# Attention stage: q loads and maximum rows issued by ScalarE instead of the sync engine

## The chip, the cores and the metric

The kernel runs as one program on one core of a Trainium2 chip. The metric is the device time of one execution in microseconds (us); less is better.

## The reference, cut to what matters

The reference takes x of 16 sequences by 1024 tokens by 256 features through four residual blocks: a gated recurrence, a feed-forward, a relative-position attention, and the same feed-forward again. The change touches the attention alone:

```python
qkv = (x @ Wqkv.T + bqkv).reshape(b, s, h, 3 * hd)      # b 16, s 1024, h 16 heads, hd 16
content = einsum('bhik,bhjk->bhij', q, k) / scale
offsets = clip(idx[None, :] - idx[:, None], -w, w) + w  # w 128
rp = einsum('bhik,rk->bhir', q, Wr) + br                # a table of 257 offsets per row
pos = take_along_axis(rp, offsets, axis=-1)
attn = softmax(content + pos, axis=-1)
out = einsum('bhij,bhjk->bhik', attn, v)
```

## The kernel before

Three functions run one after the other: `project` (recurrence, first feed-forward, and q, k, v written to DRAM), `attend`, and `finish` (residual sum, second feed-forward). `attend` works on 128 pairs: 16 sequences by 8 groups of two heads. One pair is one body of 16 steps, a step being one head and one block of 128 keys. A body overlaps four pairs: body n does the scores, exponentials and values of pair n, the row maxima of pair n+1, the position tables of pair n+2, and the outputs of pair n-1. Bodies run in a loop of three (three buffers of q, k, v and positions), with some unrolled ahead of and behind it; the loop makes 41 turns, so 123 bodies are in it. The order of every engine's work is written out by hand; engines meet at semaphores only.

The chain that makes the position matrix is long. TensorE multiplies a block of q with the offset vectors (`table`, line 1155); ScalarE copies the product out of PSUM (`take_table`, line 996); GpSimd splits it into two half-precision parts (lines 981 and 983); the sync engine (SP) writes the tables of two heads to DRAM (`write_tables`, line 908), and once that has landed reads them back with a skewed stride (`read_windows`, line 916). The read windows are added by TensorE to the maxima and the scores. There are eight such writes and eight such reads in a body, at the odd steps: a read, which waits for the write issued two steps before, and then the next write. TLAG = 2 sets that tables of pair n+2 begin at step 2 of body n.

SP issues everything else too, in this order within body n:

- step 0: a wait for the last scores of body n-1, then `load_q` for pair n+2: six DMAs (lines 882, 884 and 886, once for each head)
- step 1: a read and a write of tables
- step 3: `load_k` (six DMAs, lines 893 and 895) and `load_v` (line 899), then a read and a write
- step 4: `load_mrow` half 0 (two small DMAs, line 924): the negated row maxima, which VectorE copied out of PSUM (line 1045), become a row of q
- step 6: the store of the outputs; step 12: `load_mrow` half 1
- steps 5, 7, ... 15: a read and a write each

`table` of pair n+2 waits at step 2 (its u is 0) for all six loads of q. `scores_main` waits at step 0 for both maximum rows of its pair. ScalarE does, in each step, `take_table` and then `exp` (line 1001), and at step 2 the copy of the outputs (line 991). The scores of two steps alternate between two PSUM buffers, so `scores_main` of step s waits for the exponential of step s-2, and `table` waits until the table before it was copied.

Of the kernel before, what the change touches and what calls it, by code (L numbers as in the profile page):

```python
# [26 lines left out]
D = 256  # L27
NF = D // P
S = 1024
CH = 512  # L30
NC = S // CH
NT = CH // P
HEADS = 16
HD = D // HEADS
# [4 lines left out]
HP = 2  # L39
# [8 lines left out]
STEPS = NTI * HP  # L48
HB = 64
NSL = 3  # L50
# [4 lines left out]
TGS = 4  # L55
# [3 lines left out]
R_FAR = R_ONE + 2  # L59
R_MAX = R_FAR + 4  # L60
# [3 lines left out]
def dram(t, offset, ap):  # L64

    return bass.AP(tensor=t.tensor, offset=offset, ap=ap)
# [714 lines left out]
def attend(nc, a, scr, nb):  # L781
    npairs = nb * NPR
    LOOPS = (npairs - 2) // NSL
    with ExitStack() as ctx:
# [71 lines left out]
        @block.sync  # L856
        def _(sp):
            sp.wait_ge(blank, 3)
            sp.dma_start(ident[:], a["ident"]).then_inc(c_loaded, 16)
            for hh in range(HP):  # L860
                r = hh * HB
                sp.dma_start(sel[r + R_ONE:r + R_MAX + 1, :], a["sel"]).then_inc(c_loaded, 16)
                sp.dma_start(w32[r + R_ONE:r + R_FAR, :], a["br_pad"].unsqueeze(0).to_broadcast([2, TW])).then_inc(c_loaded, 16)
                sp.dma_start(w32[r:r + 2 * HD, :], dram(a["wr_pad"], 0, [[TW, HD], [0, 2], [1, TW]])).then_inc(c_loaded, 16)
                sp.dma_start(w32[r + 2 * HD:r + 3 * HD, :], a["wr_pad"]).then_inc(c_loaded, 16)

            sp.dma_start(dram(scr["tab"], 0, [[TR, P], [P * TR, HP * NTI], [1, P - 1]]),
                         zeros[:].unsqueeze(1).to_broadcast([P, HP * NTI, P - 1])).then_inc(zeros_written, 16)

            sp.wait_ge(wt_split, 3)  # L870
            for hh in range(HP):
                for w, r0, r1 in ((w_hi, 0, 2 * HD), (w_lo, 2 * HD, 3 * HD), (w_hi, R_ONE, R_ONE + 1), (w_lo, R_ONE + 1, R_FAR)):
                    sp.dma_start(wt[hh * HB + r0:hh * HB + r1, :], w[hh * HB + r0:hh * HB + r1, :]).then_inc(wt_loaded, 16)
            sp.wait_ge(rows_set, TGS + 6 * NSL)

            part, pair = nb * D * S, HP * HD * S

            def load_q(n, slot):

                for hh in range(HP):  # L880
                    r = hh * HB
                    sp.dma_start(qs[slot][r:r + 2 * HD, :],
                                 dram(scr["q"], n * pair + hh * S, [[HP * S, HD], [part, 2], [1, S]])).then_inc(q_loaded[slot], 16)
                    sp.dma_start(qs[slot][r + 2 * HD:r + 3 * HD, :],
                                 dram(scr["q"], n * pair + hh * S, [[HP * S, HD], [1, S]])).then_inc(q_loaded[slot], 16)
                    sp.dma_start(qs[slot][r + R_FAR:r + R_FAR + 4, :],
                                 dram(scr["far"], n * (HP * S) + hh * S, [[nb * HEADS * S, 4], [1, S]])).then_inc(q_loaded[slot], 16)

            def load_k(n, slot):
                for hh in range(HP):  # L890
                    r = hh * HB
                    for v in (LEFT, RIGHT):
                        sp.dma_start(ks[slot][r:r + 2 * HD, v, :],
                                     dram(scr["k"], n * pair + hh * S, [[HP * S, HD], [0, 2], [1, S]])).then_inc(k_loaded[slot], 16)
                    sp.dma_start(ks[slot][r + 2 * HD:r + 3 * HD, :, :],
                                 dram(scr["k"], part + n * pair + hh * S, [[HP * S, HD], [0, 2], [1, S]])).then_inc(k_loaded[slot], 16)

            def load_v(n, slot):
                sp.dma_start(vs[slot][:].rearrange("p t w -> p (t w)"),
                             dram(scr["v"], n * (P * NTI * HP * VW), [[NTI * HP * VW, P], [1, NTI * HP * VW]]))\  # L900
                  .then_inc(v_loaded[slot], 16)

            def write_tables(n, c):


                sp.wait_ge(tab_lo, n * STEPS + HP * c + HP)
                wait_pos(sp, pos_loaded[c % TGS], rounds_of(n, c) * 16)
                sp.dma_start(dram(scr["tab"], c * HP * P * TR + P - 1, [[TR, P], [P * TR, HP], [1, WW]]),
                             tab[c % TGS][:]).then_inc(tab_written[c % TGS], 16)

            def read_windows(n, slot, c):

                if isinstance(n, int) and n == 0 and c == 0:
                    sp.wait_ge(zeros_written, 16)
                sp.wait_ge(tab_written[c % TGS], rounds_of(n, c) * 16 + 16)
                sp.dma_start(pos[slot][:, c],
                             dram(scr["tab"], c * HP * P * TR + P - 1, [[TR - 1, P], [P * TR, HP], [1, WW]]))\
                  .then_inc(pos_loaded[c % TGS], 16)

            def load_mrow(n, slot, h):  # L920
                sp.wait_ge(mrow_copied, n * 2 + h + 1)
                for hh in range(HP):
                    r = hh * HB + R_MAX
                    sp.dma_start(qs[slot][r:r + 1, h * CH:(h + 1) * CH],
                                 mrow[h][hh * NT:(hh + 1) * NT, :]).then_inc(mrow_loaded[h], 16)

            def store_att(n):
                sp.wait_ge(att_done, n + 1)
                sp.dma_start(dram(scr["att"], n * (P * NTI * HP * HD), [[NTI * HP * HD, P], [1, NTI * HP * HD]]),
                             att[:].rearrange("p t w -> p (t w)")).then_inc(att_stored, 16)  # L930

            def body(n, j, gen, on):
                for s in range(STEPS):
                    if s == 0 and on[2]:
                        if on[-1]:
                            sp.wait_ge(st_ready, n * STEPS)
                        load_q(n + 2, (j + 2) % NSL)
                    if s == 3 and on[2]:
                        load_k(n + 2, (j + 2) % NSL)
                        if on[-1]:  # L940
                            sp.wait_ge(av_done, n * NTI)
                        load_v(n + 2, (j + 2) % NSL)
                    if s == 4 and on[1]:
                        load_mrow(n + 1, (j + 1) % NSL, 0)
                    if s == 6 and on[-1]:
                        store_att(n - 1)
                    if s == 12 and on[1]:
                        load_mrow(n + 1, (j + 1) % NSL, 1)
                    if s % HP == 1:
                        for back, put in ((2, read_windows), (0, write_tables)):  # L950
                            if s - back >= TLAG:
                                d, c = 2, (s - back - TLAG) // HP
                            else:
                                d, c = 1, (STEPS + s - back - TLAG) // HP
                            if on[d]:
                                if put is read_windows:
                                    read_windows(n + d, (j + d) % NSL, c)
                                else:
                                    write_tables(n + d, c)

            turns(sp, body)
            sp.wait_ge(att_stored, 16 * npairs)

# [22 lines left out]

        @block.scalar
        def _(act):
            def copy_o(n):
                act.wait_ge(av_done, n * NTI + NTI)  # L990
                act.activation(os_[:], o_bank[:], ACT.Identity).then_inc(o_copied, 1)  # L991

            def take_table(p, u):
                act.wait_ge(tab_ready, p * STEPS + u + 1)
                wait_pos(act, tab_lo, p * STEPS + u + 1 - T32)
                act.activation(tab32[u % T32][:], tab_bank[:, 0:TW], ACT.Identity).then_inc(tab_taken, 1)  # L996

            def exp(n, s):
                act.wait_ge(st_ready, n * STEPS + s + 1)
                wait_pos(act, av_done, n * NTI + s // HP + 1 - PTS // HP)  # L1000
                act.activation(pt[s % PTS][:], st[s % 2][:], ACT.Exp).then_inc(exp_done, 1)  # L1001

            def body(n, j, gen, on):
                for s in range(STEPS):
                    if s == 2 and on[-1]:
                        copy_o(n - 1)
                    if on[2 if s >= TLAG else 1]:
                        take_table(*table_of(n, s))
                    if on[0]:
                        exp(n, s)  # L1010

            turns(act, body)

# [468 lines left out]
```

## Time and profile before

| what | value |
|---|---|
| median of 3 runs | 7694.12 us (7687.57 to 7702.89) |
| profiled execution | 7705.6 us, span 7703.8 us |
| TensorE clock granted, mean | 0.853 of full speed |

The profile shows one execution. Times in its views are us from the start of the span. SPq and ACTq are the sequencers of the sync engine and of ScalarE; a DMA's row on one of them is the time in which it is issued, not that in which it lands.

### The profile page before, as it was taken

To read this page: it belongs to the slowest core of one execution; us is meant where nothing else is said; L and a number is where in the kernel's file an instruction comes from. 1 tells how busy PE (TensorE), PEld (TensorE's weight loads), DVE (VectorE), ACT (ScalarE), POOL (GpSimd) and SP (SyncE) were. 2 spreads that over 40 slices of the span, in tenths; PEclk is the share of its full clock that TensorE was granted. 3 is DMA by queue.
4 is the path that set the end of the run, shared out by engine and by line. 5 is a ranking of instruction groups with operands and counts; after the bars stand their busy time and mean duration, and the time that the engine had idled before them with its cause. 6 is when DMAs were issued, how large, how long until landed. Compare 5 with 4: busy or idle time off the path is not lost. (4 is left out here: it accounts for less than half of the span.)

```text
span 7703.8 us, 142167 instructions
## 1 busy us (share of the span) xinstructions
PE 6318.9 (82%) x44672; PEld 3048.4 (40%) x44672; DVE 4658.7 (60%) x7823; ACT 4032.1 (52%) x5618; POOL 4534.8 (59%) x4753
## 2 busy tenths in 40 slices
PE   5787877588888888888888888888888888888566
PEld 3444444233334333333333333333334333343344
DVE  6888888555555555555555554555555555454899
ACT  4555555255555555555555555555555555555333
POOL 3444444466666666666666666666666666665677
PEclk9999999778888888888888888888888888888788
DMA  1222222366566656565656565566556566565322
GB/s 53 77 67 83 67 79 71 112 193 194 189 192 197 189 192 191 189 194 189 198 185 191 192 191 191 186 193 197 191 191 197 189 198 188 187 196 159 98 91 78
DMA packets 839494, 1233.40 MB, mean 160 GB/s; under 512 B 74032, under 2 KB 784756, under 8 KB 839028
## 3 DMA queue, kind: packets, MB, share of 16 engines
q1 hardware_dynamic: 839028, 1226.00, 50.0%
q8 instruction: 437, 7.16, 0.4%
q14 instruction: 29, 0.24, 0.0%
HBM read 635.31 MB, written 589.82 MB: 159 GB/s over the span
## 5 line engine op out<-in xcount | busy, mean ns | idle before, releaser
L1071 DVE TENSOR_REDUCE at_mx_sb<-at_mx 128x1 f32<-128x512 f32 x4096 | 2670.3, 687 | 2534.9 <-PE at_mx L1144 1812.6
L981 POOL TENSOR_TENSOR at_tab<-at_tab,at_one 128x384 f16<-128x384 f32 x2048 | 1693.9, 827 | 1927.8 <-ACT at_tab L996 1927.3
L1001 ACT ACTIVATE at_p<-at_st 128x1024 f32<-128x1024 f32 x2048 | 2097.1, 1024 | 677.1 <-PE at_st L1113 581.7
L996 ACT ACTIVATE at_tab<-at_tab_bank 128x384 f32<-128x384 f32 x2048 | 1001.4, 489 | 1867.6 <-PE at_tab_bank L1155 1861.6
L983 POOL TENSOR_TENSOR at_tab<-at_tab,at_tab 128x384 f16<-128x384 f32 x2048 | 1872.3, 914 | 160.9
L1132 PE MATMUL at_mx<-at_k,at_q 54*128 54x512 f16 (+3 forms) x5376 | 1645.7, 374 | 92.6 <-DVE at_mx_sb L1071 77.9
L1104 PE MATMUL at_st<-at_q,at_k 55*128 55x512 f16 (+3 forms) x5376 | 1407.0, 366 | 195.7 <-issue 161.9
L1155 PE MATMUL at_tab_bank<-at_wt,at_q 50*128 50x384 f16 x2048 | 763.7, 373 | 541.8 <-DMA at_q<-scr_far 536.3
L1173 PE MATMUL at_o<-at_p,at_v 128*32 128x512 f32 x8192 | 1171.5, 658 | 0.2 <-ACT at_p L1001 0.2
L1113 PE MATMUL at_st<-at_ident_h,at_pos 128*128 128x128 f16 x11264 | 1122.8, 242 | 0.0
L1113 PEld LDWEIGHTS at_st<-at_ident_h,at_pos 128*128 128x128 f16 x11264 | 926.5, 111 | 115.6 <-issue 28.1
L1104 PEld LDWEIGHTS at_st<-at_q,at_k 55*128 55x128 f16 x5376 | 353.0, 98 | 1192.1 <-issue 907.8
L1144 PE MATMUL at_mx<-at_pos,at_ident_h 128*128 128x256 f16 (+2 forms) x2560 | 745.6, 330 | 0.0
L1132 PEld LDWEIGHTS at_mx<-at_k,at_q 54*128 54x128 f16 x5376 | 400.0, 97 | 541.9 <-DVE at_mx_sb L1071 483.3
L1144 PEld LDWEIGHTS at_mx<-at_pos,at_ident_h 128*128 128x128 f16 x2560 | 212.9, 101 | 692.7 <-issue 692.7
L1155 PEld LDWEIGHTS at_tab_bank<-at_wt,at_q 50*128 50x128 f16 x2048 | 210.3, 103 | 699.1 <-issue 629.0
L258 POOL TENSOR_TENSOR f_xk<-f_xk 128x1024 f16<-128x1024 f32 x64 | 149.8, 2341 | 280.7 <-ACT f_xk L249 280.7
L1173 PEld LDWEIGHTS at_o<-at_p,at_v 128*32 128x32 f32 x8192 | 187.2, 115 | 217.6 <-issue 150.4
L122 PE MATMUL fi_bank<-fi_ffn_wv,f_ka 128*128 128x256 f16 x768 | 118.5, 315 | 175.9 <-POOL f_ka L258 149.6
L291 POOL TENSOR_TENSOR f_ka<-f_kr 128x512 f32<-128x512 f32 x128 | 200.8, 1589 | 38.4 <-ACT f_kr L279 38.4
L1184 PE MATMUL at_o<-at_ident,at_os 128*128 128x68 f32 x1024 | 220.0, 384 | 0.7 <-ACT at_os L991 0.7
L1184 PEld LDWEIGHTS at_o<-at_ident,at_os 128*128 128x128 f32 x1024 | 197.2, 287 | 14.6 <-ACT at_os L991 1.6
(179 smaller groups left out, 6178.3 us busy)
## 6 DMA issues: line engine op xcount, KB each, us to landing
scr_tab<-at_tab SPq DMA_DIRECT2D x1024, 448.0 KB, 4.7
at_pos<-scr_tab SPq DMA_DIRECT2D x1024, 448.0 KB, 3.9
at_k<-scr_k SPq DMA_DIRECT2D x768, 64.0 KB, 3.2
scr_v<-pj_vp SPq DMA_DIRECT2D x32, 1024.0 KB, 5.3
at_v<-scr_v SPq DMA_DIRECT2D x128, 256.0 KB, 2.7
pj_xl<-in_x SPq DMA_DIRECT2D x32, 512.0 KB, 6.0
scr_x<-pj_xb SPq DMA_DIRECT2D x32, 512.0 KB, 3.0
at_q<-scr_q SPq DMA_DIRECT2D x256, 64.0 KB
```

The costliest lines, as they stand in the source:

```text
L981: pool.tensor_tensor(part[:, 0:TW], src[:], one[:].to_broadcast([P, TW]), ALU.mult).then_inc(tab_hi, 1)
L983: pool.tensor_tensor(part[:, LO:WW], src[:], part[:, 0:TW], ALU.subtract).then_inc(tab_lo, 1)
L996: act.activation(tab32[u % T32][:], tab_bank[:, 0:TW], ACT.Identity).then_inc(tab_taken, 1)
L1001: act.activation(pt[s % PTS][:], st[s % 2][:], ACT.Exp).then_inc(exp_done, 1)
L1071: dve.tensor_reduce(mx[i // NT][:, kh, col:col + 1], mx_bank[kh][:], AX_X, ALU.max, negate=True)\
L1104: mm = pe.matmul(st[s % 2][:, ia * P:ib * P], ks[slot][r0:r1, v, jt * P:(jt + 1) * P], qs[slot][r0:r1, ia * P:ib * P], start=(at == 0), st ...
L1113: mm = pe.matmul(st[s % 2][:, i * P:(i + 1) * P], pos[slot][:, i, hh, x + w0:x + w0 + P], ident_h[:], start=False, stop=(x == LO), skip_gr ...
L1132: mm = pe.matmul(mx_bank[kh][:, (ja - j0) * P:(jb - j0) * P], qs[slot][r0:r1, i * P:(i + 1) * P], ks[slot][r0:r1, v, ja * P:jb * P], start ...
L1144: pe.matmul(mx_bank[kh][:, (ja - kh * NT) * P:(jb - kh * NT) * P], ident_h[:], pos[slot][:, i, hh, (ja - i + 1) * P:(jb - i + 1) * P], sta ...
L1155: pe.matmul(tab_bank[:, 0:TW], qs[slot][r0:r1, i * P:(i + 1) * P], wt[r0:r1, :], start=True, stop=True)\
L1173: mm = pe.matmul(o_bank[r0:r0 + VW, :], vs[slot][:, jt, hh * VW:(hh + 1) * VW], pt[(HP * jt + hh) % PTS][:, half * CH:(half + 1) * CH], st ...
L1184: mm = pe.matmul(out[:, t], os_[:, t * P:(t + 1) * P], pick, start=True, stop=True)
```

## The change

`load_q` and `load_mrow` move word for word from the sync engine's program to ScalarE's, and their `dma_start` and `wait_ge` are ScalarE's then. `load_q` stands behind the exponential of step 0, `load_mrow` behind those of steps 5 and 13 (before: steps 4 and 12 of SP). SP keeps its wait for the scores at step 0. ScalarE waits once at its start for the buffers' constant rows. Nothing else differs: the DMAs are the same in number, shape and size.

```diff
 @@ sync engine, body
                 for s in range(STEPS):
-                    if s == 0 and on[2]:
-                        if on[-1]:
-                            sp.wait_ge(st_ready, n * STEPS)
-                        load_q(n + 2, (j + 2) % NSL)
+                    if s == 0 and on[2] and on[-1]:
+                        sp.wait_ge(st_ready, n * STEPS)
...
-                    if s == 4 and on[1]:
-                        load_mrow(n + 1, (j + 1) % NSL, 0)
                     if s == 6 and on[-1]:
                         store_att(n - 1)
-                    if s == 12 and on[1]:
-                        load_mrow(n + 1, (j + 1) % NSL, 1)
 @@ scalar engine
+            act.wait_ge(rows_set, TGS + 6 * NSL)
+            def load_q(n, slot):
+                for hh in range(HP):
+                    r = hh * HB
+                    act.dma_start(qs[slot][r:r + 2 * HD, :], dram(scr["q"], ...)).then_inc(q_loaded[slot], 16)
+                    act.dma_start(qs[slot][r + 2 * HD:r + 3 * HD, :], dram(scr["q"], ...)).then_inc(q_loaded[slot], 16)
+                    act.dma_start(qs[slot][r + R_FAR:r + R_FAR + 4, :], dram(scr["far"], ...)).then_inc(q_loaded[slot], 16)
+            def load_mrow(n, slot, h):
+                act.wait_ge(mrow_copied, n * 2 + h + 1)
+                for hh in range(HP):
+                    act.dma_start(qs[slot][r:r + 1, h * CH:(h + 1) * CH], mrow[h][...]).then_inc(mrow_loaded[h], 16)
...
                     if on[0]:
                         exp(n, s)
+                    if s == 0 and on[2]:
+                        load_q(n + 2, (j + 2) % NSL)
+                    if s in (5, 13) and on[1]:
+                        load_mrow(n + 1, (j + 1) % NSL, s // 8)
```

## Rows read from the trace of the kernel before

**Rows 1.** The page: busy time and share of each engine.

```profile
PE 6318.9 (82%) x44672; PEld 3048.4 (40%) x44672; DVE 4658.7 (60%) x7823; ACT 4032.1 (52%) x5618; POOL 4534.8 (59%) x4753
```

**Rows 2.** Who waited for whom: us in total, times, longest us.

```profile
ACT at_tab L996 <- PE at_tab_bank L1155: 1861.6, 1266, 30.6
...
PE at_tab_bank L1155 <- DMA at_q<-scr_far: 536.3, 121, 28.1
...
PE at_st L1104 <- issue: 161.9, 39, 5.8
...
PE at_st L1104 <- DMA at_q<-at_mrow: 33.5, 22, 4.4
```

**Rows 3.** The waits of the sync engine's queue.

```profile
SPq L916 <- DMA scr_tab<-at_tab: 2592.3, 865, 6.3
...
SPq L908 <- POOL at_tab L983: 347.5, 284, 3.3
```

**Rows 4.** Instructions that write q: count, ns min/median/max, first and last start.

```profile
L924 SPq DMA_DIRECT2D at_q<-at_mrow x512: 572/636/1285, 1529.2 to 7103.9; - x171
L882 SPq DMA_DIRECT2D at_q<-scr_q x256: 568/632/674, 1479.0 to 7041.8; - x128
```

**Rows 5.** DMA issues: count, KB each, median us to landing.

```profile
scr_tab<-at_tab SPq DMA_DIRECT2D x1024, 448.0 KB, 4.7
...
at_k<-scr_k SPq DMA_DIRECT2D x768, 64.0 KB, 3.2
...
at_v<-scr_v SPq DMA_DIRECT2D x128, 256.0 KB, 2.7
...
at_q<-scr_q SPq DMA_DIRECT2D x256, 64.0 KB
...
at_q<-scr_q SPq DMA_DIRECT2D x256, 32.0 KB
...
at_q<-scr_far SPq DMA_DIRECT2D x256, 8.0 KB
```

**Rows 6.** Timeline of the sync engine's queue over one body: start us, us, instruction.

```profile
3094.41 0.36 SPq L908 DMA_DIRECT2D scr_tab<-at_tab  x1
3094.99 0.67 SPq L882 DMA_DIRECT2D at_q<-scr_q  x1
...
3098.39 0.26 SPq L886 DMA_DIRECT2D at_q<-scr_far  x1
3099.09 0.40 SPq L916 DMA_DIRECT2D at_pos<-scr_tab  x1
3099.66 0.39 SPq L908 DMA_DIRECT2D scr_tab<-at_tab  x1
...
3106.38 0.39 SPq L916 DMA_DIRECT2D at_pos<-scr_tab  x1
3106.97 0.38 SPq L908 DMA_DIRECT2D scr_tab<-at_tab  x1
3107.39 1.40 SPq L924 DMA_DIRECT2D at_q<-at_mrow  x2
...
3113.10 0.36 SPq L908 DMA_DIRECT2D scr_tab<-at_tab  x1
...
3139.43 0.36 SPq L908 DMA_DIRECT2D scr_tab<-at_tab  x1
```

**Rows 7.** Timelines of ScalarE and TensorE: exponential of step 0, first table, two bodies.

```profile
3006.80 1.02 ACT L1001 ACTIVATE at_p<-at_st 128x1024 f32<-128x1024 f32 x1 [0.38 <-PE at_st L1113]
...
3012.45 0.33 PE L1155 MATMUL at_tab_bank<-at_wt,at_q 50*128 50x384 f16 x1 [1.26 <-DMA at_q<-scr_far]
...
3090.85 1.02 ACT L1001 ACTIVATE at_p<-at_st 128x1024 f32<-128x1024 f32 x1
...
3100.01 0.50 PE L1155 MATMUL at_tab_bank<-at_wt,at_q 50*128 50x384 f16 x1 [5.71 <-DMA at_q<-scr_far]
```

**Rows 8.** Line 994 (behind the exponential in ScalarE's program), window 3006.5 to 3008.

```profile
L994 ACTq ALU_OP  x1: 35/35/35, 3006.8 to 3006.8; - x1
```

More of the change, by code:

```diff
@@ L876, in _ @@
             part, pair = nb * D * S, HP * HD * S
[L878 to L887, printed above, removed]
             def load_k(n, slot):
@@ L918, in read_windows @@
                   .then_inc(pos_loaded[c % TGS], 16)
[L920 to L925, printed above, removed]
             def store_att(n):
@@ L988, in _ @@
         def _(act):
+            act.wait_ge(rows_set, TGS + 6 * NSL)
+            part, pair = nb * D * S, HP * HD * S
+            def load_q(n, slot):
+                for hh in range(HP):
+                    r = hh * HB
+                    act.dma_start(qs[slot][r:r + 2 * HD, :],
+                                 dram(scr["q"], n * pair + hh * S, [[HP * S, HD], [part, 2], [1, S]])).then_inc(q_loaded[slot], 16)
+                    act.dma_start(qs[slot][r + 2 * HD:r + 3 * HD, :],
+                                 dram(scr["q"], n * pair + hh * S, [[HP * S, HD], [1, S]])).then_inc(q_loaded[slot], 16)
+                    act.dma_start(qs[slot][r + R_FAR:r + R_FAR + 4, :],
+                                 dram(scr["far"], n * (HP * S) + hh * S, [[nb * HEADS * S, 4], [1, S]])).then_inc(q_loaded[slot], 16)
+            def load_mrow(n, slot, h):
+                act.wait_ge(mrow_copied, n * 2 + h + 1)
+                for hh in range(HP):
+                    r = hh * HB + R_MAX
+                    act.dma_start(qs[slot][r:r + 1, h * CH:(h + 1) * CH],
+                                 mrow[h][hh * NT:(hh + 1) * NT, :]).then_inc(mrow_loaded[h], 16)
             def copy_o(n):
```

## The prediction, as it stood before the run

> **What bounds the kernel now.** I read the page first. TensorE is the busiest engine, at 82% of the span, and no other passes 60% [rows 1]; so TensorE has gaps, and the next question is what ends them. The view of waits has one row that meets this change: the first table of a pair waits for the last load of q, 121 times, 536.3 us in all, 4.43 us each time [rows 2]. That is one stall in nearly every one of 128 bodies. The maximum rows, the other thing moved, cost TensorE only 33.5 us [rows 2].
>
> Why is q late? The timeline of the sync queue shows it. SP reaches its step 0 behind the others: in the body shown the exponential of step 0 starts at 3090.85, and SP issues the first load of q at 3094.99 [rows 6, 7], 4.14 us later, behind the table write at 3094.41. The last of the six is issued at 3098.39 + 0.26 = 3098.65, so the six take 3.66 us, and the table starts at 3100.01, 1.36 us behind that.
>
> Why is SP late? The queue's own waits say so: 865 of 1024 reads wait for the write before them to land, 2592.3 us, while only 284 writes wait for GpSimd's tables, 347.5 us [rows 3]. So SP is a chain of its own: write, landing (median 4.7 us [rows 5]), read, next write. In the body shown the last five links, 3113.10 to 3139.43, take 5.27 us each [rows 6], and eight times that is 42.1 us. The whole body takes 3139.43 - 3094.41 = 45.02 us on SP. The mean over all bodies comes from the starts of the q loads: (7041.8 - 1.9 - 1479.0) / 127 = 43.8 us, the 1.9 us being the distance between the heads' issues [rows 4, 6]. SP's chain sets the body; TensorE meets it at the q load and waits there.
>
> There is one relief every three bodies. TensorE stops 39 times for 4.15 us each with nothing but issue named, 161.9 us [rows 2], about once a turn of the loop; SP catches up then. In the body behind such a stop the table follows the exponential after 3012.45 - 3006.80 = 5.65 us and waits 1.26 us. In the other two of the three it looks as at 3100.01: 9.16 us, and a wait of 5.71 us [rows 7].
>
> **The change, part by part: q on ScalarE.** The profile shows no DMA issued by ScalarE, so I bound it. What the sequencer does next after an exponential is shown: its register instruction stands at 3006.8, when the exponential itself starts, not at its end at 3007.82 [rows 7, 8]. So I take the six issues to begin about 0.1 us after the exponential starts, and to take SP's 3.66 us. With 1.4 us to land, the table can start 0.1 + 3.66 + 1.4 = 5.2 us after the exponential, in every body. If the issues waited for the exponential's end it would be 6.2 us; if ScalarE's issue cost twice SP's, 8.9 us. I take 5.2, since the nearest rows are SP's for the same instructions. Over three bodies the path of TensorE then loses (5.65 - 5.2) + 2 x (9.16 - 5.2) = 8.4 us, 2.8 us a body: 43.8 becomes 41.0.
>
> What stands behind the issues on ScalarE is the table copy and the exponential of step 1, some 2.7 us later than now. GpSimd waits for that copy, and SP's write at step 1 for GpSimd. TensorE meets neither before step 3, and at step 2 it waits for q anyway; that is the cover, and were q faster, these would be the next late thing.
>
> **The maximum rows on ScalarE.** Two issues take 1.40 us together [rows 6]. They overlap the exponential (1.02 us) and leave about 0.5 us. Behind them ScalarE copies a table, and before 1266 of these copies it now stands idle 1.47 us for TensorE [rows 2]: hidden. Their wait for VectorE's copy adds nothing, since TensorE passes that same semaphore at steps 4 and 12, ahead of the scores that the exponentials of 5 and 13 need. The half issued at step 13 must land before the next step 0, two steps on; late by some tenths it would cost TensorE up to 0.5 us a body, which has cover as long as SP's chain is the longer one.
>
> **SP without both.** This decides. SP's issues of q lie inside the landing of a table write: behind the write at 3094.41 the read comes at 3099.09, 4.68 us later, which is the median landing [rows 5, 6]; q's issue had ended 0.44 us before. So taking q's issue from SP frees 0.0 to 0.2 us there. The same holds for the maximum rows: issued at 3107.39, done at 3108.79, well inside the landing. What may shrink is the links behind. The write at 3099.66 is followed by the next at 3106.97, 7.31 us, and that by one at 3113.10, 6.13 us: together 2.9 us over two plain links of 5.27. In them SP issues k and v (6 x 64 + 256 = 640 KB), right behind q (2 x (64 + 32 + 8) = 208 KB [rows 5]), whose landing reaches into them. By bytes a quarter, 0.7 us, is q's. The bounds are 0 (the bytes only move and slow another link) and 1.7 us (all links at 5.27, 42.1 instead of 43.8). I take 0.5, near the share by bytes, because the 208 KB still have to cross at some time.
>
> **The sum.** A body is the longer of two chains: TensorE's at 41.0 us and SP's at 43.8 - 0.5 = 43.3. SP's decides, and the gain is 0.5 us, not 2.8. Over the loop's 123 bodies this is 62 us. TensorE's stall does not vanish: it moves from q to the read windows at line 1132, once SP has fallen back by the slack between a read and its use. The profiled execution, 7705.6, would come to 7644; it stands 11.5 us above the median of the runs shown, so the median becomes 7694 - 62 = 7632 us.
>
> The Trainium skill speaks against more: "DMA: Bandwidth & Descriptors", section "Issuing engines are not separate DMA queues", says that whichever engine starts them, DMAs run on the same 16 engines, and that several issuers save only the time to initiate. The trace agrees that far, that the 3.66 us of issue are hidden beneath a landing; by that rule alone the sum would be 0 us on SP's chain, the second rival below.
>
> **Rivals.** *TensorE's chain becomes the bound.* If SP's links fall to 5.1 us and the links with k shrink to it, 41.0 us decide: 123 x 2.8 = 344 us, 7350 us. For it: 347.5 us of SP's waits are for GpSimd, which TensorE's stall makes late [rows 3]. Against: every plain link shown is at 5.27, without q in it. Parts of the way, 7500 to 7560, are likelier than all.
>
> *SP's chain stays as long as it is.* Landings make it, not issues, and q's bytes come back as slower landings elsewhere: 43.8 us, 7694 us, within 0.2% (15 us, about what can be told from no change).
>
> *Slower: ScalarE's issues are dear.* q is then late by ScalarE's doing, at the same table. At twice SP's cost the table comes 8.9 us behind the exponential in every body, against (5.65 + 2 x 9.16) / 3 = 8.0 now: +0.9 us a body, 7694 + 111 = 7805 us. It decides from 6.5 us for the six, 1.8 times SP's. For it: no row prices a DMA on ScalarE, and issues on SP do stretch, to 1285 ns for a maximum row against a median of 636 [rows 4]. Against: the q issues themselves have never passed 674 ns at line 882. The skill's "Perfetto Trace Analysis", section "DMA Instruction — HWDGE (DVE, Sync)", says that an issue first locks the descriptor generator for itself, so that two issuers may wait for each other; no row here shows it, and the time by it is this rival's.
>
> **Chances and range.** SP's chain a little shorter, 7632 (7560 to 7675): 0.50. A larger gain, towards 7350: 0.14. No change: 0.17. Slower: 0.19. So faster 0.64, same 0.17, slower 0.19. The range 7480 to 7725 leaves out the deep end of the larger gain (0.05) and most of the slower case (0.15).
>
> **What the profile after would show.** Right: the wait of line 1155 for q falls from 4.4 to about 1 to 2 us a body; a new or longer wait of line 1132 for the read windows; SP's waits at line 908 for GpSimd nearly gone and at line 916 longer; a body of 43.3 us. Wrong: ScalarE's DMA rows well over 632 ns; the table more than 6.2 us behind the exponential; line 908 still waiting as often, which would mean SP is not the longer chain; or a body at 41 us with no waits for read windows.

## The result, and the profile after

The changed kernel took 7744.66 us (median of 4 runs, 7736.5 to 7751.86); the kernel before took 7696.4 us (4 runs). The ratio is 1.0061, interval 1.0046 to 1.0076: slower by 0.6%, where 0.8% faster was forecast.

The profiled execution has a span of 7734.7 us, 30.9 more than before. In the views PE is TensorE, PEld its weight loads, ACT ScalarE, POOL GpSimd and SP the sync engine. The waits of the changed kernel (who waited, for what: us in total, times, longest us) answer to [rows 2]:

```profile
ACT at_tab L994 <- issue: 362.9, 122, 3.5
PE at_mx L1134 <- DMA at_pos<-scr_tab: 347.7, 290, 4.1
...
PE at_tab_bank L1157 <- DMA at_q<-scr_far: 288.6, 116, 29.5
```

The first table's wait for q fell from 536.3 to 288.6 us. In its place TensorE waits 347.7 us for the read windows. ScalarE's table copies stand 362.9 us behind its own issues of q. In the kernel before, the wait for the windows was:

```profile
PE at_mx L1132 <- DMA at_pos<-scr_tab: 6.6, 4, 2.3
```

The sync queue's own waits, answering to [rows 3]:

```profile
SPq L905 <- DMA scr_tab<-at_tab: 3401.5, 814, 6.3
...
SPq L904 <- DMA scr_tab<-at_tab: 373.7, 85, 6.4
...
SPq L897 <- POOL at_tab L959: 42.1, 81, 6.6
```

SP hardly ever waits for GpSimd's tables now, 42.1 us against 347.5. It waits for its writes to land, 3401.5 + 373.7 us. So SP runs its chain without a pause, and everyone else keeps its time. The timeline of the sync queue over most of a body (start us, us, instruction), answering to [rows 6]:

```profile
3092.91 0.36 SPq L905 DMA_DIRECT2D at_pos<-scr_tab  x1
3093.44 0.36 SPq L897 DMA_DIRECT2D scr_tab<-at_tab  x1
3097.86 0.36 SPq L905 DMA_DIRECT2D at_pos<-scr_tab  x1
3098.42 0.36 SPq L897 DMA_DIRECT2D scr_tab<-at_tab  x1
3103.30 0.36 SPq L905 DMA_DIRECT2D at_pos<-scr_tab  x1
3103.87 0.36 SPq L897 DMA_DIRECT2D scr_tab<-at_tab  x1
3108.40 0.36 SPq L905 DMA_DIRECT2D at_pos<-scr_tab  x1
...
3113.81 0.36 SPq L897 DMA_DIRECT2D scr_tab<-at_tab  x1
3114.37 1.29 SPq L882 DMA_DIRECT2D at_k<-scr_k  x2
...
3118.59 0.36 SPq L888 DMA_DIRECT2D at_v<-scr_v  x1
3119.00 0.45 SPq L905 DMA_DIRECT2D at_pos<-scr_tab  x1
3119.66 0.47 SPq L897 DMA_DIRECT2D scr_tab<-at_tab  x1
```

In the first three links shown each read comes as its write lands, 4.4 to 4.9 us behind it, and the next write 0.5 to 0.6 us behind the read. The link (the time from one table write to the next) that holds the loads of k and v, 3113.81 to 3119.66, takes 5.85 us with nothing of q on this queue.

The body's length comes from the first and last start of the 1024 table writes (the two times at the end of each row), 1023 links apart, eight links to a body. Before:

```profile
L908 SPq DMA_DIRECT2D scr_tab<-at_tab x1024: 359/360/2778, 1488.3 to 7089.5; - x171
```

After:

```profile
L897 SPq DMA_DIRECT2D scr_tab<-at_tab x1024: 359/360/2802, 1493.9 to 7120.2; - x171
```

That is 43.80 us before and 44.00 after: 0.20 us a body, 25.1 us over the 1023 links. A further 5.6 us lie ahead of the first write.

### The profile page after: what moved, and what is told of

Same layout as the page of the kernel before. It is cut to its first block and busy times, and to the rows that moved or that the text cites. A ratio compares the mean times of both kernels' runs of the same rounds, so it can differ in the third digit from the quotient of the medians.

```text
span 7734.7 us, 142622 instructions
## 1 busy us (share of the span) xinstructions
PE 6368.6 (82%) x44672; PEld 3059.9 (40%) x44672; DVE 4658.8 (60%) x7823; ACT 4042.5 (52%) x5618; POOL 4518.4 (58%) x4753
## 5 line engine op out<-in xcount | busy, mean ns | idle before, releaser
L999 ACT ACTIVATE at_p<-at_st 128x1024 f32<-128x1024 f32 x2048 | 2096.1, 1024 | 576.3 <-PE at_st L1115 492.8
L1134 PE MATMUL at_mx<-at_k,at_q 54*128 54x512 f16 (+3 forms) x5376 | 1602.8, 375 | 396.1 <-DMA at_pos<-scr_tab 347.7
L1175 PE MATMUL at_o<-at_p,at_v 128*32 128x512 f32 x8192 | 1227.8, 687 | 0.2 <-ACT at_p L999 0.2
L1157 PE MATMUL at_tab_bank<-at_wt,at_q 50*128 50x384 f16 x2048 | 759.8, 371 | 294.3 <-DMA at_q<-scr_far 288.6
L291 POOL TENSOR_TENSOR f_ka<-f_kr 128x512 f32<-128x512 f32 x128 | 173.7, 1377 | 26.3 <-ACT f_kr L279 26.3
```

The source lines that it names most:

```text
L1134: mm = pe.matmul(mx_bank[kh][:, (ja - j0) * P:(jb - j0) * P], qs[slot][r0:r1, i * P:(i + 1) * P], ks[slot][r0:r1, v, ja * P:jb * P], start ...
L1157: pe.matmul(tab_bank[:, 0:TW], qs[slot][r0:r1, i * P:(i + 1) * P], wt[r0:r1, :], start=True, stop=True)\
L1175: mm = pe.matmul(o_bank[r0:r0 + VW, :], vs[slot][:, jt, hh * VW:(hh + 1) * VW], pt[(HP * jt + hh) % PTS][:, half * CH:(half + 1) * CH], st ...
```

## The experiments

The first runs were to tell four theories apart. *A*: SP's chain of write, landing and read sets the body, so a DMA taken off SP's program changes only who waits. *C*: the time in which the DMA engines move bytes sets the links. *F*: q's bytes, now on a second queue, slow the table traffic. *B*: the maximum rows on ScalarE cost something. The letters of the later runs (D and E, G and H) are explained in what was expected of them. Each kernel was timed beside the kernel before on the same chip (medians 7706.17 and 7707.16 us, 13 runs each).

### Only q on ScalarE

The maximum rows go back to the sync engine:

```diff
 @@ the changed kernel, sync engine's body
+                    if s == 4 and on[1]:
+                        load_mrow(n + 1, (j + 1) % NSL, 0)
...
+                    if s == 12 and on[1]:
+                        load_mrow(n + 1, (j + 1) % NSL, 1)
 @@ scalar engine's body
-                    if s in (5, 13) and on[1]:
-                        load_mrow(n + 1, (j + 1) % NSL, s // 8)
```

> Only the q loads are issued by ScalarE, the maximum rows stay on the sync engine. Theory A (once q no longer waits for SP, SP's chain of table write, landing, read runs without a pause and sets the body at 44.0 us): the whole change is here, ratio 1.004 to 1.008, and writes wait for GpSimd under 60 us in all. Rival B (the maximum rows on ScalarE cost something at steps 6 and 14): ratio 0.998 to 1.002 here.

7742.77 us, ratio 1.0055 (1.0037 to 1.0073). The whole change is here, as A has it; the writes wait 62.9 us for GpSimd, a little over the 60 expected. The writes run from 1493.3 to 7120.4, 44.0 us a body. Where TensorE waits has moved again (waits of this kernel):

```profile
PE at_st L1108 <- DMA at_q<-at_mrow: 288.4, 94, 5.8
...
PE at_mx L1136 <- DMA at_pos<-scr_tab: 109.4, 91, 3.2
```

SP, late, now brings the maximum rows late as well, and TensorE waits 288.4 us for them and less for the windows: the same body, waited for at another line.

### Only the maximum rows on ScalarE

The kernel before, with `load_mrow` alone moved as in the change.

> Only the maximum rows are issued by ScalarE, q stays on the sync engine. Theory A: nothing, ratio 0.998 to 1.002, and the first table still waits some 530 us for q. Rival B: 1.004 to 1.008.

7712.54 us, ratio 1.001 (0.9999 to 1.0021). The first table still waits for q:

```profile
PE at_tab_bank L1153 <- DMA at_q<-scr_far: 575.4, 123, 28.2
```

B falls: this half of the change does nothing that can be measured.

### Reads two steps later, in both kernels

One number changes: a read waits for a write issued four steps before it instead of two. The write behind the read in SP's program is no longer held up by a landing.

```diff
 @@ sync engine's body, in the changed kernel and in the one before
-                        for back, put in ((2, read_windows), (0, write_tables)):
+                        for back, put in ((4, read_windows), (0, write_tables)):
```

In the changed kernel:

> The changed kernel, with each read of windows put two steps later (it then waits for a write issued four steps before, not two). Theory A: the landing leaves SP's chain, TensorE's chain decides, a body of 41.5 to 42.5 us, 7500 to 7600 us. Rival C (the links are set by the time in which the DMA engines move the bytes, not by the wait for a landing): a body of 44 us still, 7700 to 7760 us.

7261.22 us, ratio 0.9444 (0.9406 to 0.9483). The sync queue's waits:

```profile
SPq L897 <- POOL at_tab L959: 2731.4, 771, 10.4
...
SPq L905 <- DMA scr_tab<-at_tab: 149.1, 129, 2.7
```

In the kernel before:

> The kernel before, with each read two steps later. Theory A: SP is no longer behind at step 0, q is issued with the start of the exponential of step 0 or ahead of it, the first table follows it after 5 to 6 us instead of 7.8, a body of 41 to 42 us, 7350 to 7500 us: better than the changed kernel with the same edit or equal to it. Rival C: 7680 to 7710 us.

7128.42 us, ratio 0.9244 (0.9228 to 0.926). Its sync queue's waits, and then two links of its timeline:

```profile
SPq L908 <- POOL at_tab L983: 1855.7, 684, 5.0
...
SPq L916 <- DMA scr_tab<-at_tab: 32.0, 55, 1.3
```

```profile
3024.67 0.36 SPq L908 DMA_DIRECT2D scr_tab<-at_tab  x1
3025.08 0.46 SPq L916 DMA_DIRECT2D at_pos<-scr_tab  x1
3028.59 0.36 SPq L908 DMA_DIRECT2D scr_tab<-at_tab  x1
```

The read stands 0.41 us behind a write now, with no wait for any landing, and the write behind it waits for GpSimd. SP issues q with the start of the exponential of step 0 or ahead of it, as A had it, and the first table follows the exponential after a median of 4.9 us (over 105 bodies; 5 to 6 expected). In both kernels SP has turned from the one who is waited for into the one who waits. C falls: the same bytes move in bodies of 40.1 us (writes from 1494.4 to 6627.0) and 39.2 us (1491.8 to 6506.6). The gain passed what A had said, by 239 and 222 us beyond its lower ends, so the sizes were not understood to the full. A's sizes came from traces with a granted clock of 0.85; here it was 0.885 and 0.898, and how much of the surplus that is, no run separates. The gain is the larger one with q on SP, as A allowed. Why that is so, the last experiment asks.

### q's bytes left out

```diff
 @@ the changed kernel, load_q; TensorE then waits for the two remaining loads
+                    if isinstance(n, int) and n < NSL:
                         act.dma_start(qs[slot][r:r + 2 * HD, :], ...
                         act.dma_start(qs[slot][r + 2 * HD:r + 3 * HD, :], ...
                     act.dma_start(qs[slot][r + R_FAR:r + R_FAR + 4, :], ...
```

> The changed kernel, with 192 of the 208 KB of q left out from the fourth pair on: ScalarE issues only the two loads of 8 KB, so later pairs use old q rows. Theory A (SP's links are landings of table writes, q's bytes weigh little in them): a body of 43.7 to 44.0 us, 7710 to 7745 us. Rival F (q's bytes on a second queue slow the table traffic, and that is what the change lost): a body of 43.0 to 43.4 us, 7630 to 7680 us.

7736.78 us, ratio 1.0032 (1.0018 to 1.0045). The time is as A has it, the body 0.1 us over its 43.7 to 44.0. The wait for q is gone but for 33.2 us, and TensorE waits for the windows all the more:

```profile
PE at_mx L1135 <- DMA at_pos<-scr_tab: 723.9, 541, 4.5
```

The writes run from 1492.7 to 7130.7: 44.1 us a body. F falls: without 192 KB of q in each body the chain isn't shorter. So in the changed kernel q's lateness is no longer in the sum at all. Nor are ScalarE's issues: four of six went with the bytes, the wait of the table copies behind them fell from 362.9 to 2.4 us, and the body did not get shorter.

### Half of each read

Each read brings one of its two heads.

```diff
 @@ the changed kernel, read_windows
-                sp.dma_start(pos[slot][:, c],
-                             dram(scr["tab"], ..., [[TR - 1, P], [P * TR, HP], [1, WW]]))\
+                heads = HP if isinstance(n, int) and n < NSL else 1
+                sp.dma_start(pos[slot][:, c, 0:heads],
+                             dram(scr["tab"], ..., [[TR - 1, P], [P * TR, heads], [1, WW]]))\
```

> The changed kernel, with each read of windows cut to one of its two heads from the fourth pair on (224 instead of 448 KB; the other head's windows stay old). Theory G (a table write lands later because the read issued 0.55 us before it goes first: 4.9 us behind a read, 3.6 to 3.9 when it comes 2 us later): the write now lands in 3.8 to 4.2 us, the chain shortens to under 40 us and TensorE's chain decides, 7350 to 7600 us. Rival H (a landing is a fixed latency): still 4.7 to 4.9 us, 7700 to 7750 us.

7315.31 us, ratio 0.9495 (0.9468 to 0.9522). The DMA issues of this kernel (count, KB each, median us to landing):

```profile
scr_tab<-at_tab SPq DMA_DIRECT2D x1024, 448.0 KB, 3.5
...
at_pos<-scr_tab SPq DMA_DIRECT2D x1000, 224.0 KB, 2.6
```

The writes, unchanged at 448 KB, land after a median of 3.5 us instead of the changed kernel's 4.7:

```profile
scr_tab<-at_tab SPq DMA_DIRECT2D x1024, 448.0 KB, 4.7
```

Part of that is not the read's size, since SP now also pauses for GpSimd (730.8 us in all), and a write behind a pause lands sooner (shown further down). With like compared with like, the writes that start 0.45 to 0.65 us behind their read land after a mean of 3.83 us here (560 writes) and 4.83 us in the changed kernel (1001). So 1.0 us of a write's landing goes with half of the read issued ahead of it. G's mechanism holds and H falls; G's figures did not: the median landing is below its 3.8 to 4.2 us, the body at 40.6 us (writes from 1493.1 to 6683.3) not under 40, and the time 35 us below its range.

### q sooner on ScalarE

The changed kernel with the later reads, and `load_q` ahead of the table copy of step 0 instead of behind its exponential.

```diff
 @@ scalar engine's body
                 for s in range(STEPS):
+                    if s == 0 and on[2]:
+                        load_q(n + 2, (j + 2) % NSL)
                     if s == 2 and on[-1]:
                         copy_o(n - 1)
...
                         exp(n, s)
-                    if s == 0 and on[2]:
-                        load_q(n + 2, (j + 2) % NSL)
```

> The changed kernel with reads two steps later (7261 us), and ScalarE issues q ahead of the table copy of step 0 instead of behind the exponential of step 0. Theory D (there only the lateness of q costs): TensorE's wait for q goes from 205 us to under 60, 7080 to 7180 us. Rival E (the 3.6 us of issue in ScalarE's program cost by themselves, as the copies and exponentials behind them come later): 7230 to 7330 us.

7089.01 us, ratio 0.9192 (0.9163 to 0.9221), the fastest of all and ahead of both kernels by 8%. The wait for q in the changed kernel with the later reads, and then the waits of this one:

```profile
PE at_tab_bank L1157 <- DMA at_q<-scr_far: 204.9, 100, 29.5
```

```profile
ACT at_tab L994 <- issue: 432.4, 108, 8.7
...
PE at_tab_bank L1157 <- ACT at_tab L994: 143.7, 115, 2.0
...
PE at_tab_bank L1157 <- DMA at_q<-scr_far: 49.8, 33, 29.6
```

The wait for q falls from 204.9 to 49.8 us, as D has it; but TensorE now waits 143.7 us (before this edit 5.0) for a table copy that stands behind ScalarE's issues, so a part of E is true as well. q's place in ScalarE's program was worth 172 us (7261.22 - 7089.01) once SP's chain was out of the way.

## Why the prediction was wrong

**Right: who waits for whom.** SP's chain was named as the bound, with 2.8 us a body of TensorE's path as a gain that can't be had. The stall moved from q to the windows, the waits for GpSimd nearly vanished, and those for landings grew, all as written. Taking the landing out of the chain then gave 5.6% and 7.6%; no kernel that does all its work gained without that.

**Right: what ScalarE's issues cost.** The timelines of ScalarE and TensorE in the changed kernel, answering to [rows 7]:

```profile
3100.12 1.02 ACT L999 ACTIVATE at_p<-at_st 128x1024 f32<-128x1024 f32 x1
3100.30 0.67 ACTq L973 DMA_DIRECT2D at_q<-scr_q  x1
...
3103.61 0.27 ACTq L977 DMA_DIRECT2D at_q<-scr_far  x1
3104.06 0.49 ACT L994 ACTIVATE at_tab<-at_tab_bank 128x384 f32<-128x384 f32 x1 [2.91 <-issue]
...
3107.19 0.33 PE L1157 MATMUL at_tab_bank<-at_wt,at_q 50*128 50x384 f16 x1 [2.43 <-DMA at_q<-scr_far]
```

The issues begin 0.18 us after the exponential's start, inside it (0.1 was taken), and six of them take 3103.61 + 0.27 - 3100.30 = 3.58 us (3.66 was taken). The rival of dear issues falls. **Off in size:** the landing. The table starts 3107.19 - 3103.88 = 3.31 us behind the last issue, where 1.4 was taken from SP's rows, and so 7.07 us behind the exponential, not 5.2; over 105 bodies the medians are 3.2 and 6.95 us (in the kernel before 1.45 and 8.0). With the later reads, where ScalarE issues the same loads, the median is 1.4 again, which points to SP's unbroken traffic and not to the issuer. By the prediction's own working TensorE's chain would then be some 42.8 us (an estimate, 41.0 + 6.95 - 5.2). It didn't matter to the sum, as the other chain was longer.

**Wrong: "SP without both", the 0.5 us.** The step took a quarter of the long links behind q for q's own, by bytes. The link in which k and v are issued and the two behind it did get shorter, by 0.25, 0.50 and 0.44 us (means over 101 bodies of the starts of the table writes: 6.47, 6.03 and 5.88 us became 6.22, 5.52 and 5.44). But the next two got longer by 1.24 us together (4.31 and 4.91 became 5.23 and 5.22), and the body by 0.2. The step also puts k and v into two links; both kernels issue them in the first alone. And it wasn't bytes that made the second and third link shorter. Each link is two stretches: from a write to its read, which is the landing, and from that read to the next write, in which SP may pause for GpSimd. In those two links the second stretch fell from 1.32 and 2.03 us to 0.54 and 0.53, while the landing's grew from 4.70 and 3.85 to 4.99 and 4.91.

What the step overlooked is what SP's pauses were worth. The prediction expected SP's waits for GpSimd to go, 347.5 us [rows 3] or 2.7 us a body, and named them in favour of its first rival; its sum has no term for them, neither for the time that SP wins nor for the landings behind them. Over the same 101 bodies the stretches from read to write fell by 2.63 us a body (7.11 to 4.47), and those from write to read grew by 2.82 (36.72 to 39.54). Two links of the kernel before, from its sync queue's timeline, show the trade:

```profile
3029.20 0.37 SPq L916 DMA_DIRECT2D at_pos<-scr_tab  x1
3030.24 0.36 SPq L908 DMA_DIRECT2D scr_tab<-at_tab  x1
3033.89 0.36 SPq L916 DMA_DIRECT2D at_pos<-scr_tab  x1
3034.42 0.36 SPq L908 DMA_DIRECT2D scr_tab<-at_tab  x1
3038.98 0.36 SPq L916 DMA_DIRECT2D at_pos<-scr_tab  x1
```

A write 1.04 us behind its read landed after 3.65 us; one 0.53 us behind it after 4.56. The pause of 0.5 us was given back with interest. These two are no exception: of all writes of that kernel, the 703 that start 0.50 to 0.65 us behind their read land after a mean of 4.81 us, the 131 at 0.8 to 1.5 us after 4.05, and the 131 still later after 3.04. That a write issued right behind a read waits on the way for that read's bytes agrees with the halved reads. So the chain before was already as fast as a chain without pauses, 43.8 against 44.0 us, although it paused; removing the pauses could not shorten it.

The second rival, that landings make the chain and moving an issue brings nothing, came nearest, in mechanism and in time, but it blamed q's bytes for the slower landings, and without 192 KB of them a body was no shorter. The Trainium skill's sentence ("DMA: Bandwidth & Descriptors", section "Issuing engines are not separate DMA queues"), that several issuers save only the time to initiate, agrees with the trace: the 3.6 us saved on SP lay beneath a landing.

**Left open.** Why the chain without pauses is 0.2 us a body longer than with them isn't settled. It doesn't look like chance: the two kernels with q on SP and the reads unchanged have 43.8 us, the three with q on ScalarE and the reads unchanged 44.0 to 44.1, one profiled execution each. Leaving out q's bytes rules those out, and the two halves of the change rule out the maximum rows. No run put a pause back into SP's chain by hand, so the trade of pauses for landings is read from the traces and from the halved reads alone. The 25.1 us of the bodies and the 5.6 us ahead of them make up 30.7 of the 30.9 us between the profiled executions; the start of the first write varies by 10 us between the kernels (1488.3 before, 1496.7 with the maximum rows alone moved, 1498.4 in the fastest), so the 5.6 us may be chance. Between the medians there are 48.3 us, because the profiled execution before stands 9.2 us above its median and the one after 8.2 us below.

## What to carry to other kernels

When one queue's chain of write, landing and read sets the time, moving another transfer off that queue frees only time that lay beneath a landing; look first at what is queued behind the wait for a landing, and let it wait for an older transfer (7.6% here, with one number changed). A pause in such a chain isn't lost time until it is shown that the next landing doesn't get longer without it. And a wait that vanishes at one line is to be looked for at the next: here it went from q to the windows, and in one experiment to the maximum rows, with the body's length unmoved.

## What the runs showed of the hardware that was not expected

- The first table started a median of 3.2 us behind the last of the six loads of q when ScalarE issued them beside SP's unbroken table traffic, 1.45 us when SP issued them, and 1.4 us when ScalarE issued them in the kernel whose reads wait for older writes.
- A 448 KB write landed after a median of 4.7 us where it followed a 448 KB read, 3.5 us where the read had 224 KB, and 3.6 us where reads waited for older writes. In the kernel before it landed after a mean of 4.81 us when it started 0.50 to 0.65 us behind the read, and 3.04 us when it started 1.5 us or more behind it.
- In the body shown ScalarE began to issue DMAs 0.18 us after an exponential of 1.02 us had started, and six took 3.58 us there against 3.66 us on SP; ScalarE's data path stood idle for 2.91 us before the table copy behind them.
- The mean granted TensorE clock, between its levels of 1.2 and 2.4 GHz, was 0.853 of full speed before, 0.885 and 0.898 with the later reads (changed kernel, kernel before) and 0.906 in the fastest. It was 0.878 with q's bytes left out, too, at 44.1 us a body: a higher clock did not shorten a body that SP's chain sets.
